# Summing attention's four column strips before the store, and one stage for division, residual, norm and router

## The diff under test

After each chunk's copy, GpSimd moves the upper 64 partitions down with a multiplication by one, adds them to the lower 64, does the same with 32, and issues one store of 9 rows. `att` in DRAM has a quarter of the rows. ScalarE's copy waits for GpSimd's first addition of two chunks before, where it waited for a store. The two stages behind attention become one, unrolled over 14 units of 448 tokens, each with two images on 128 partitions; the sum `t3` stays in SBUF. Here is the diff, cut to its core:

```diff
-        o4 = m.sb("o4", [128, 2, CH])
+        o4, low = m.sb("o4", [128, 2, CH]), m.sb("low", [64, 2, CH])
+        o2, o1 = m.sb("o2", [64, 2, CH]), m.sb("o1", [32, 2, CH])
...
                         pv_mm.wait(act, n * NG + (dh * NG + i))
-                        act.wait_ge(out[bank], (it + (p + dh) // 2) * (64 * NJ) + 64 * ((h * NJ + c) // 2))
+                        halved.wait_free(act, n * NJ + (dh * NJ + c))
                         act.activation(o4[:, bank, :], ps_o[:, 0:CH], ACT.Copy).then_inc(copied.sem, 1)
...
                     bank = (p * NJ + c) % 2
                     copied.wait(pool, n * NJ + c)
-                    for k in range(4):
-                        pool.dma_start(A["att"][bass.ds(n * 4 + k, 1), :, c * CH:c * CH + CH].rearrange("g r t -> (g r) t"),
-                                       o4[32 * k:32 * k + HD + 1, bank, :]).then_inc(out[bank], 16)
+                    summed.wait_free(pool, n * NJ + c)
+                    pool.tensor_tensor(low[:, bank, :], o4[64:128, bank, :], one[64:128, :].broadcast_to([64, CH]), ALU.mult).then_inc(lowered.sem, 1)
+                    lowered.wait(pool, 2 * (n * NJ + c))
+                    pool.tensor_tensor(o2[:, bank, :], o4[0:64, bank, :], low[:, bank, :], ALU.add).then_inc(halved.sem, 1)
+                    halved.wait(pool, n * NJ + c)
+                    pool.tensor_tensor(low[0:32, bank, :], o2[32:64, bank, :], one[32:64, :].broadcast_to([32, CH]), ALU.mult).then_inc(lowered.sem, 1)
+                    lowered.wait(pool, 2 * (n * NJ + c) + 1)
+                    pool.wait_ge(out[bank], it * (16 * NJ) + 16 * ((p * NJ + c) // 2))
+                    pool.tensor_tensor(o1[:, bank, :], o2[0:32, bank, :], low[0:32, bank, :], ALU.add).then_inc(summed.sem, 1)
+                    summed.wait(pool, n * NJ + c)
+                    pool.dma_start(A["att"][bass.ds(n, 1), :, c * CH:c * CH + CH].rearrange("g r t -> (g r) t"),
+                                   o1[0:HD + 1, bank, :]).then_inc(out[bank], 16)
...
-def add_attention(nc, sems, A):
...
-                for b in range(B):
-                    added.wait_free(sp, j * B + b)
-                    rows = A["att"][b * HEADS * 4:b * HEADS * 4 + HEADS * 4].rearrange("n r t -> (n r) t")
-                    for i in range(NR):
-                        sp.dma_start(o[:, b, i, :], rows[R * i:R * i + R, bass.ds(j * CH, CH)]).then_inc(x_in[b], 16)
-                    sp.dma_start(x[:, b, :], A["a2"][:, bass.ds(j * CH + b * L, CH)]).then_inc(x_in[b], 16)
...
+def after_attention(nc, sems, A):
...
+            for n in range(N):
+                i, j = divmod(n, NJ)
+                num_mm.wait_free(sp, n, RO)
+                den_mm.wait_free(sp, n, RO)
+                for s in range(2):
+                    rows = A["att"][(i + 2 * s) * HEADS:(i + 2 * s) * HEADS + HEADS].rearrange("n r t -> (n r) t")
+                    sp.dma_start(o[:, n % RO, s, :], rows[:, j * CH:j * CH + CH]).then_inc(o_in[n % RO], 16)
+                added.wait_free(sp, n, RX)
+                sp.dma_start(x[:, n % RX, :], halves("a2")[:, :, columns(n)]).then_inc(x_in[n % RX], 16)
...
+            for n in range(N + 4):
+                if n < N:
+                    pe.wait_ge(o_in[n % RO], 32 * (n // RO + 1))
+                    for kind, ps, used, mm in ((1, ps_den, lds, den_mm), (0, ps_num, quots, num_mm)):
+                        used.wait_free(pe, n, 2)
+                        for s in range(2):
+                            mult = pe.matmul(ps[n % 2][C * s:C * s + C, 0:CH], pick[:, kind, :], o[:, n % RO, s, :],
+                                             start=True, stop=True, tile_position=(0, C * s))
+                        mult.then_inc(mm.sem, 1)
+                if 1 <= n <= N:
+                    u = n - 1
+                    added.wait(pe, u)
+                    a3_done.wait_free(pe, u, 2)
+                    pe.matmul(ps_cen[u % 2][:, 0:CH], center[:], t3[:, u % RW, :], start=True, stop=True).then_inc(cen_mm.sem, 1)
+                if 2 <= n <= N + 1:
+                    u = n - 2
+                    squares.wait(pe, u)
+                    lns.wait_free(pe, u, 1)
+                    pe.matmul(ps_var[:, 0:CH], mean[:], sq[:, u % RW, :], start=True, stop=True).then_inc(var_mm.sem, 1)
+                if n >= 4:
+                    u = n - 4
+                    a3_done.wait(pe, u)
+                    w_read.wait_free(pe, u, 1)
+                    pe.matmul(ps_w[:, 0:CH], wr[:], a3[:, u % RW, :], start=True, stop=True).then_inc(w_mm.sem, 1)
...
+            for n in range(N + 2):
+                if n < N:
+                    den_mm.wait(act, n)
+                    recs.wait_free(act, n, RW)
+                    act.activation(ld[:, n % RW, :], ps_den[n % 2][:, 0:CH], ACT.Ln).then_inc(lds.sem, 1)
+                if 1 <= n <= N:
+                    u = n - 1
+                    cen_mm.wait(act, u)
+                    var_mm.wait_free(act, u, RW)
+                    act.activation(sq[:, u % RW, :], ps_cen[u % 2][:, 0:CH], ACT.Square).then_inc(squares.sem, 1)
+                if n < N:
+                    lds.wait(act, n)
+                    quots.wait_free(act, n, RW)
+                    act.activation(rec[:, n % RW, :], ld[:, n % RW, :], ACT.Exp, scale=-1.0).then_inc(recs.sem, 1)
+                if n >= 2:
+                    u = n - 2
+                    var_mm.wait(act, u)
+                    rstds.wait_free(act, u, RW)
+                    act.activation(ln[:, u % RW, :], ps_var[:, 0:CH], ACT.Ln, bias=eps[:]).then_inc(lns.sem, 1)
+                    lns.wait(act, u)
+                    a3_done.wait_free(act, u, RW)
+                    act.activation(rstd[:, u % RW, :], ln[:, u % RW, :], ACT.Exp, scale=-0.5).then_inc(rstds.sem, 1)
...
+            for n in range(N + 5):
+                if n < N:
+                    num_mm.wait(dve, n)
+                    recs.wait(dve, n)
+                    added.wait_free(dve, n, RW)
+                    dve.tensor_tensor(y[:, n % RW, :], ps_num[n % 2][:, 0:CH], rec[:, n % RW, :], ALU.mult).then_inc(quots.sem, 1)
+                if 2 <= n <= N + 1:
+                    u = n - 2
+                    rstds.wait(dve, u)
+                    squares.wait(dve, u)
+                    w_mm.wait_free(dve, u, RW)
+                    dve.wait_ge(a3_out[u % RW], 16 * (u // RW))
+                    dve.tensor_tensor(a3[:, u % RW, :], ps_cen[u % 2][:, 0:CH], rstd[:, u % RW, :], ALU.mult).then_inc(a3_done.sem, 1)
+                if n < N:
+                    quots.wait(dve, n)
+                    dve.wait_ge(x_in[n % RX], 16 * (n // RX + 1))
+                    cen_mm.wait_free(dve, n, RW)
+                    dve.tensor_tensor(t3[:, n % RW, :], y[:, n % RW, :], x[:, n % RX, :], ALU.add).then_inc(added.sem, 1)
+                if n >= 5:
+                    u = n - 5
+                    w_mm.wait(dve, u)
+                    dve.wait_ge(w_out[u % 2], 16 * (u // 2))
+                    dve.tensor_scalar(w_row[:, u % 2, :], ps_w[0:2, 0:CH], br[:], None, ALU.add).then_inc(w_read.sem, 1)
...
+            for n in range(N + 3):
+                if n < N:
+                    a3_done.wait(pool, n)
+                    pool.dma_start(halves("a3")[:, :, columns(n)], a3[:, n % RW, :]).then_inc(a3_out[n % RW], 16)
+                if n >= 3:
+                    u = n - 3
+                    w_read.wait(pool, u)
+                    pool.dma_start(A["w"].rearrange("a (s t) -> (a s) t", s=2)[:, columns(u)], w_row[:, u % 2, :]).then_inc(w_out[u % 2], 16)
...
     run(attention)
-    run(add_attention)
-    run(layer_norm, "ln5", "t3", "a3", router=True)
+    run(after_attention)
     run(finish)
...
-           "att": (B * HEADS * 4, HD + 1, L), "t3": (C, T), "a3": (C, T), "w": (1, T)}
+           "att": (B * HEADS, HD + 1, L), "a3": (C, T), "w": (1, T)}
```

More of the change, by code:

```diff
@@ L1681, in attention @@
         joined, split, copied, steps = m.done("joined"), m.done("split"), m.done("copied"), m.sem("steps")
+        halved, summed = m.done("halved"), m.done("summed")
+        lowered, one, one_filled = m.done("lowered"), m.sb("one", [128, 1]), m.sem("one_filled")
         block = ctx.enter_context(nc.Block())
@@ L1916, in _ @@
         def _(pool):
+            pool.memset(one[:], 1.0).then_inc(one_filled, 1)
+            pool.wait_ge(one_filled, 1)
+            halved.start(pool)
+            lowered.start(pool)
+            summed.start(pool)
             engine(pool, "pool")
             for c in range(2):
-                pool.wait_ge(out[c], 64 * NJ * n_heads // 2)
-def add_attention(nc, sems, A):
-    R, NR = 96, HEADS * 4 * (HD + 1) // 96
+                pool.wait_ge(out[c], 16 * NJ * n_heads // 2)
+def after_attention(nc, sems, A):
+    R, N, RO, RX, RW = HEADS * (HD + 1), 2 * NJ, 3, 4, 3
@@ L1927, in add_attention @@
     with ExitStack() as ctx:
[L1928 to L1932, removed]
-        w_in = m.sem("w_in")
```

(65 more changed lines are left out.)

## What the kernel has to compute

```python
def _L1_attn_ref(x, W_qkv, b_qkv):
    ...
    attn = jnp.einsum('bhqd,bhkd->bhqk', q, k) + _block_mask(Nn)
    attn = jax.nn.softmax(attn, axis=-1)
    out = jnp.einsum('bhqk,bhkd->bhqd', attn, v)
    return jnp.transpose(out, (0, 2, 1, 3)).reshape(B_, Nn, C)
...
def _L1_ffn_ref(x, attention_mask, wr, br, w1, b1, w2, b2):
    weights = (jnp.einsum('bsd,do->bso', x, wr) + br)[..., 0]
    ...
h = _layernorm(h + _L1_attn_ref(h, L1_attn_W_qkv, L1_attn_b_qkv), axis=-1)
h = _layernorm(h + _L1_ffn_ref(h, ...), axis=-1)
```

## Baseline

| what | value |
|---|---|
| time, median of 3 | 5376.9 us |
| profiled execution | 5373.53 us, its span 5371.9 us |
| attention, main part | 3085 to 5030 us of the span |
| stage of division and residual | 5030 to 5168 us |
| norm and router | 5168 to 5248 us |
| last stage | 5248 us to the end |
| smallest distance between two copies of a chunk, in the last head | 7.1 us |
| stores of attention | 896, with 15.8 KB each, 0.50 us of GpSimd to issue one |
| loads of the strips in the next stage | 84, with 168 KB each |
| last store issue of the norm and router stage | ends at 5238.3 us |

### Profiler output for the unedited kernel

One profiled execution on the slowest core, in us unless ns is written; L12 is line 12 of the kernel. 1 busy time (PEld: TensorE's weight loads), 2 busy tenths in 40 slices (PEclk: granted clock), 3 DMA queues, 4 the chain that ended last, 5 costly groups with the idle time before them and its releaser, 6 DMA issues. The chain is left out here.

```text
span 5371.9 us, 88804 instructions
## 1 busy us (share of the span) xinstructions
PE 4266.8 (79%) x24208; PEld 1340.5 (25%) x24208; DVE 3966.8 (74%) x4656; ACT 3048.6 (57%) x6198; POOL 1879.9 (35%) x1858
## 2 busy tenths in 40 slices
PE   5856677777777775986579999999999999999657
PEld 1223111111111122434422222222222222222222
DVE  2458799999999932654498888888888888887124
ACT  2457455555555545120048777777777777787434
POOL 0022799999999921011002121111121121121131
PEclk9988566666666687995579999999999999999888
DMA  5356211111111021024412222222222222221342
GB/s 113 86 156 236 61 42 42 41 32 37 41 42 41 29 77 44 21 57 121 137 33 51 50 50 50 50 44 43 43 50 50 50 50 49 45 48 29 91 119 54
DMA packets 209174, 336.83 MB, mean 63 GB/s; under 512 B 77010, under 2 KB 164988, under 8 KB 207996
## 3 DMA queue, kind: packets, MB, share of 16 engines
q1 hardware_dynamic: 148664, 237.91, 18.4%
q0 software_dynamic: 51680, 88.47, 6.1%
q10 hardware_dynamic: 8420, 5.42, 0.4%
HBM read 212.96 MB, written 117.76 MB: 62 GB/s over the span
## 5 line engine op out<-in xcount | busy, mean ns | idle before, releaser
L1832 DVE TENSOR_REDUCE sb_att_pm<-att_ps_m 128x2 f32<-128x784 f32 (+10 forms) x1920 | 1873.3, 1026 | 384.5 <-PE att_ps_m L1791 327.4
L1814 ACT ACTIVATE sb_att_prob<-att_ps_s 128x448 f32<-128x448 f32 (+5 forms) x3744 | 1701.1, 535 | 593.3 <-PE att_ps_s L1762 512.0
L1857 POOL DMA_DIRECT2D mid_att<-sb_att_o x896 | 448.1, 501 | 2141.4 <-ACT sb_att_o L1821 2013.5
L1762 PE MATMUL att_ps_s<-sb_att_qb,sb_att_kb 64*128 64x448 bf16 (+5 forms) x3744 | 926.2, 355 | 135.8 <-issue 56.7
L1777 PE MATMUL att_ps_o<-sb_att_prob,sb_att_vh 128*32 128x448 f32 (+5 forms) x7488 | 1003.4, 542 | 0.0
L914 DVE TENSOR_TENSOR_SCAN sb_scan_h<-scan_ps_dt,sb_scan_last,sb_scan_drive 128x448 f32<-128x448 f32 x896 | 963.7, 1131 | 0.0
L946 POOL TENSOR_TENSOR sb_scan_ch<-sb_scan_h,sb_scan_mid 128x896 f32<-128x896 f32 x448 | 921.1, 2078 | 8.3 <-DVE sb_scan_h L914 7.7
L878 ACT ACTIVATE scan_ps_dt<-scan_ps_dt,sb_scan_a_neg 128x448 f32<-128x448 f32 x896 | 506.6, 604 | 587.6 <-PE scan_ps_dt L852 587.6
L1791 PE MATMUL att_ps_m<-sb_att_kb,sb_att_qb 64*128 64x392 bf16 (+10 forms) x3840 | 621.6, 353 | 145.0 <-DVE sb_att_pm L1832 83.6
L1762 PEld LDWEIGHTS att_ps_s<-sb_att_qb,sb_att_kb 64*128 64x128 bf16 x3744 | 275.9, 93 | 982.4 <-ACT sb_att_prob L1814 870.8
L852 PE MATMUL scan_ps_dt<-sb_scan_dtq,sb_scan_sel 96*128 96x448 bf16 x896 | 364.0, 503 | 193.6 <-DVE sb_scan_h L914 193.6
(11 more groups left out here) (260 smaller groups left out, 3847.6 us busy)
## 6 DMA issues: line engine op xcount, KB each, us to landing
sb_att_qb<-mid_q_rows SPq DMA_DIRECT2D x768, 49.0 KB
sb_scan_mid<-mid_mamba SPq DMA_DIRECT2D x28, 896.0 KB
mid_mamba<-sb_inp_res POOLq DMA_DIRECT2D x28, 672.0 KB, 6.2
mid_dt_parts<-sb_inp_parts POOLq DMA_DIRECT2D x28, 672.0 KB, 6.4
sb_att_kb<-mid_k_rows SPq DMA_DIRECT2D x128, 147.0 KB
mid_att<-sb_att_o POOLq DMA_DIRECT2D x896, 15.8 KB
sb_norm_o<-mid_att SPq DMA_DIRECT2D x84, 168.0 KB
mid_vals<-sb_qk_v SPq DMA_DIRECT2D x4, 3200.0 KB
```

Of the source, the lines that this page charges most:

```text
L1762: mult = pe.matmul(ps_s[s][:, live:CH], kb2[rows, p, k0:k0 + KT], qb2[rows, p, q0 + live:q0 + CH], start=True, stop=lo >= hi)
L1814: act.activation(prob[:, s, kt % 4, live:CH], ps_s[slot(p, tile, NT, NS)[0]][:, live:CH], ACT.Exp).then_inc(exps.sem, 1)
L1832: dve.tensor_reduce(pm[:, h, t, 2 * k:2 * k + 2], ps_m[s][:, :, 0:w], AX_X, ALU.max).then_inc(max_read.sem, 1)
L1857: pool.dma_start(A["att"][bass.ds(n * 4 + k, 1), :, c * CH:c * CH + CH].rearrange("g r t -> (g r) t"), o4[32 * k:32 * k + HD + 1, bank, :] ...
```

## A guess before measuring

TensorE was taken to bound attention, and a 5.0 us loop each merged-stage unit. From the last copy, 5029 + 3 + 20 + 70 + 10 = 5132 us against 5238 us before; predicted 5268 us, between 5248 and 5296 us.

## Measured

The edit hardly moved the run time (-0.36%).

The changed kernel took 5356.7 us (median of 7 runs, 5344.3 to 5377.9), the kernel before 5379.0 us in the same sessions. The ratio is 0.9964, with a 95% interval from 0.9948 to 0.9981. The kernel became faster by about 20 us, where 108 us were forecast.

The account below looks back on a forecast made before the run.

Parts of the forecast that it names:

- 108 us were forecast: Whole kernel: 106 us from the merged stage ending at 5132 instead of 5238 us, some 108 with one store fewer.
- 70 + 10 us: Merged stage: 70 us for 14 units, with 10 us for the last unit's tail.
- 14 units follow, each held by a loop from one centring matmul to the next: Merged stage: matmul 0.9 us, four ScalarE steps of 0.54, two VectorE steps of 0.62, handovers about 0.7; together 5.0 us.
- a matmul at 0.9 us: Merged stage: the centring matmul in each unit's loop takes 0.9 us, a price from the profile before.
- TensorE's seven matmuls of a unit: Merged stage: they stay below the loop's 5.0 us if the pairs on two column halves overlap.
- GpSimd's four operations: Attention: 1.04 us each for 448 elements; with waits and one store issue some 5.3 us a chunk.
- The strips' smaller loads: Stage behind attention: paced by transfers at 153 GB/s, most of them strips that shrink to a quarter.
- The two matmuls of a pair: Merged stage: pairs on two column halves overlap, a condition for TensorE's seven matmuls staying below 5.0 us.
- The rival of the forecast: Attention: dependent GpSimd operations cost twice the estimate, adding about 400 us, ending at 5670 us; chance of slower 0.05.
- a chunk every 8.7 us: Attention: average pace from 224 chunks in the 1945 us stretch, which GpSimd's work must stay below.
- the bad case of 10.5 us a chunk: Attention, the rival's size: GpSimd's chain at 10.5 against 8.7 us adds about 400 us; chance of slower 0.05.
- The hand-over behind it: Behind attention's last copy: 20 us to the next stage's first Ln, kept, plus about 3 us more.

Follow-up runs that it names:

- the sixth: Three unused matmuls a unit added to the kernel as changed, where TensorE waits for the router's bank; 5341.9 us in one timed run.

## Afterwards

### Why the prediction was wrong

**The main cause.** The change made the kernel 20 us faster instead of 108 us, because the merged stage took 161.7 us from its first Ln to the last stage's table load where the forecast had 70 + 10 us to the last store issue, or 88 us to that mark (before, the table load came 7.8 us behind the last store issue). Its units came every 11.2 us in the steady part, from the seventh on, and not every 5 us. They were held by a ring of waits made by program order: TensorE's router matmul stands ahead of the next unit's denominators and waits until the single PSUM bank of the router is read, and VectorE reads it last in its round, behind the normalisation and the residual of later units. With that one VectorE instruction moved to the front of the round the kernel took 5310.3 us (ratio to before 0.9873 against 0.9964), and the stage 121.4 us.

**The step that failed** was "14 units follow, each held by a loop from one centring matmul to the next ... together 5.0 us". That loop exists: centring, four ScalarE steps, two VectorE steps, and the next centring. With the ring cut and the transfers repaired it was what held the units, at 4.44 us each, and the whole stage took 83.9 us, against the 88 us of the forecast. But the kernel as changed has a second and longer loop, and the forecast left its members out: TensorE's router matmul and VectorE's read of the router's row. They hand one bank back and forth, and each stands in its engine's order behind work of another unit, so that one whole round of TensorE, ScalarE and VectorE runs in series. The diff had both lines in it: the wait for a free bank with a depth of one, and the read at the end of VectorE's round. From the first unit's Ln to the last unit's the kernel as changed took 123.8 us where the forecast had 13 x 5.0 = 65 us, and from there to the table load 37.9 us where it had 5 + 10 + 8 = 23 us. With both mended these were 58.5 and 25.5 us, so the end of the stage was also put somewhat too low.

**The clock was the second half of this step.** The forecast took a matmul at 0.9 us, and expected TensorE's seven matmuls of a unit to stay below 5.0 us. In the ring the granted clock was 0.60 on average, that is, mostly the lower of its two levels (1.2 GHz), a matmul took 1.7 to 1.9 us, and the seven took 6.6 + 1.8 = 8.3 us. TensorE had been idle 3.2 us of each 11.5 us for the router's read. When those gaps were filled with unused matmuls (one timed run and its profile) the granted clock rose to 0.88 and the unit fell to 8.4 us; with the ring cut and the loads on time it was 1.00. The Trainium skill, in "TensorE: Matmul & The Clock Gate", section "HAM oscillation — how this bites in real kernels", tells of a kernel whose waits for loads between groups of matmuls bring the clock down time and again; the trace agrees, with 0.60 in the ring and 1.00 without it. Of the 6.8 us between 11.2 and 4.4 us some 3 us are the clock's, and the rest is the ring's own length, 7.6 us at its shortest under a higher clock.

**A second limit stood behind the first.** The forecast said nothing of how fast the new loads would run. The residual's load and the norm's store were written as one transfer with two pieces outermost, and with such transfers the DMA ran for long stretches at about 50 GB/s with a tenth of its engines busy. With only these cut into two transfers each, the kernel took 5341.1 us and the stage 144.6 us, so in the kernel as changed they cost 17 us of the stage, in one profiled execution of each; the intervals of the timed ratios, 0.9921 and 0.9964, overlap. With the ring cut first, they cost 37 us (121.4 to 83.9 us). With both mended the kernel took 5279.5 us, a ratio of 0.9821, or 96 us less than before. That is close to the forecast, in part by misses that offset each other: the stage was 4 us shorter than forecast, and attention 11 us longer.

**What was right.** GpSimd's four operations cost 4.1 us a chunk, by the same price as foreseen, and with the waits and the store's issue one chunk took 5.2 us (4972.02 to 4977.18 us) where 5.3 us were forecast; GpSimd had 1157 us of slack in attention. The strips' smaller loads were a gain: with the sums in attention alone and the two old stages kept, the kernel took 5346.3 us (0.9940), and the division stage 89.8 us instead of 130.2 us. The two matmuls of a pair, on two halves of the columns of the array, did overlap: at full clock a pair took 0.97 us, no more than one matmul over all columns. The rival of the forecast, GpSimd slower than a chunk, did not come about.

**What was misread without harm.** The forecast divided a stretch of 1945 us of attention by all 224 chunks and had a chunk every 8.7 us. GpSimd's 760 stores in that stretch, four a chunk, make 190 chunks, so one comes every 10.2 us. The room for the sums was larger than thought, and the bad case of 10.5 us a chunk, priced at 400 us, would by the same sum have cost some 60 us.

**What was off by little.** Attention became 4 us longer in the profiled execution, where no change was forecast, and 5 to 11 us in those of the other kernels with the sums; of the kernel before there is one profiled execution to hold against them. What in attention costs this was not tested. The hand-over behind it took 24 us, with 23 us forecast. The untouched stages ahead of attention and the last stage were 5 us longer each in the profiled execution. The other kernels with the sums speak against the change as the reason: in their profiled executions attention's table load came between 2641.4 and 2651.9 us (before: 2641.7 us), and five of the six had a last stage of 121.6 to 123.8 us, shorter than before (125.8 us); the sixth had 140.4 us. The last stage's length went with the granted clock of its second half: 0.82 to 0.85 in those five, 0.76 before, 0.72 in the kernel as changed and 0.62 in the sixth. What sets the clock there was not tested.

### What to carry to other kernels

When stages are merged and unrolled over a software pipeline, follow one full round in the program order of every engine, not only along the data: for each buffer of depth one, ask what stands before its read on the reader and what stands behind its write on the writer. A read of an old unit's result belongs at the front of the round. If the granted clock is low in a stage where no engine and no transfer is near its limit, look for such a ring first; the idle time that it makes is paid for twice. And look at the outermost dimension of each new transfer: two pieces there, and most of the DMA engines stay idle.

### What the runs showed of the hardware

With transfers whose pattern is 2 x 64 rows of 448 floats the DMA ran for long stretches at 47 to 53 GB/s, and the issue of the next two loads on the queue took 5.1 us; with the same bytes as two transfers of 64 rows ten of the first twelve slices were at 176 to 242 GB/s, and the issue took 0.72 us. Matmuls of no use, three a unit, made a stage shorter: 136.9 against 161.7 us in one profiled execution of each, while the granted clock rose from 0.60 to 0.88 in the middle of it. On GpSimd an addition of two tiles of 448 floats took 1.13 us and a multiplication by a broadcast column 0.93 us, on 64 as on 32 partitions.
